# First attention of a two-layer decoder as one straight pipeline over 128 head pairs

### Which function is being tuned?

```python
q = (x @ Wq).reshape(b, n, H, DH)
k = (x @ Wk).reshape(b, n, H, DH)
v = (x @ Wv).reshape(b, n, H, DH)
bias = slope[:, None, None] * (pos[:, None] - pos[None, :])
scores = jnp.einsum('bihd,bjhd->bhij', q, k) * scale + bias[None]
scores = jnp.where(causal[None, None], scores, jnp.float32(-1e+30))
attn = jax.nn.softmax(scores, axis=-1)
out = jnp.einsum('bhij,bjhd->bihd', attn, v).reshape(b, n, H * DH)
return out @ Wo + bo
...
```

### What was edited?

The loop over batches becomes one unrolled run of slots over all 128 pairs. The value projection of a quarter of the columns is made for both token blocks at once, six products in every odd slot, and the product of probabilities and values is made for two pairs at once in every even slot, one slot later than before for the first of them. The output of a batch moves to slot 4 of the next batch, ahead of the values' products; the turn of its normalised rows moves to slot 0 of the batch after. `x_hi` and `x_lo` have two buffers each, so the copies to a "current" buffer are gone. The output's bias is added to `x` by GpSimd ahead of time. The raw weights' buffer is used again for the turned probabilities, now for four pairs' heads. Layer 1's attention loop is unrolled as well, with its body as it was.

```diff
-        psO = ph.ps("psO", [P, 512])
+        psO = ph.ps("psO", [P, 2, S])
...
-        next_hi = ph.sb("next_hi", [P, S], F32R)
-        next_lo = ph.sb("next_lo", [P, S], F32R)
-        cur_hi = ph.sb("cur_hi", [P, S], F32R)
-        cur_lo = ph.sb("cur_lo", [P, S], F32R)
+        x_hi = ph.sb("x_hi", [P, 2, S], F32R)
+        x_lo = ph.sb("x_lo", [P, 2, S], F32R)
...
+        UNITS = B * PAIRS
+        LN_IN_AT, OUTPUT_AT, LN_AT = 4, 4, 0
+        SLOTS = UNITS + OUTPUT_AT + 1
...
+            def values_in(c):
...
+                at = slice(q * S, (q + 1) * S)
+                for j in range(BT):
+                    rows, out = slice(j * P, (j + 1) * P), psM[:, j * S:(j + 1) * S]
+                    pe.matmul(out, x_hi[:, b % 2, rows], w_hi[:, 2, at], start=True, stop=False)
+                    pe.matmul(out, x_hi[:, b % 2, rows], w_lo[:, 2, at], start=False, stop=False)
+                    mm = pe.matmul(out, x_lo[:, b % 2, rows], w_hi[:, 2, at], start=False, stop=True)
                 mm.then_inc(v_done, 1)
...
+            def values(c):
+
+                pe.wait_ge(t_kept, 4 * c + 4)
+                pe.wait_ge(v_kept, c + 1)
+                pe.wait_ge(o_kept, c)
+                for u in (2 * c, 2 * c + 1):
+                    for j, lo, hi in ((0, 0, S), (1, P, S)):
+                        for k in range(2):
+                            h = 2 * (u % PAIRS) + k
+                            pt = probT[:, 2 * (u % 4) + k, 0:S] if j == 0 else probT[:, 2 * (u % 4) + k, S:CAUSAL]
+                            mm = pe.matmul(psO[k * DH0:(k + 1) * DH0, u % 2, lo:hi], v_sb[:, j, h * DH0:(h + 1) * DH0], pt,
+                                           start=(j == 0), stop=(j == 1), skip_group_check=True)
                 mm.then_inc(pv_done, 1)
...
+            for n in range(SLOTS):
+                b, p = divmod(n, PAIRS)
+                if live(n):
+                    scores(n)
+                if live(n - 2):
+                    turn(n - 2, 0)
+                if p == LN_IN_AT and b + 1 < B:
+                    pe.wait_ge(v_kept, 4 * b + 2)
+                    ln_in.turn(pe, b + 1, psM)
...
+                if live(n + 1):
+                    project(n + 1)
+                if live(n) and p % 2:
+                    values_in(n // 2)
+                if p == LN_AT and b >= 2:
+                    pe.wait_ge(v_kept, 4 * b)
+                    ln.turn(pe, b - 2, psM)
+                if live(n - 2):
+                    turn(n - 2, 1)
...
+                if p == OUTPUT_AT and b >= 1:
+                    output(b - 1)
+                if p % 2 == 0 and live(n - 4):
+                    values(n // 2 - 2)
...
+            for n in range(SLOTS):
+                b, p = divmod(n, PAIRS)
+                if live(n - 2):
+                    keep_t(n - 2, 0)
+                if p == LN_IN_AT and b + 1 < B:
+                    ln_in.keep(act, b + 1, psM[:, 0:S])
...
+                if live(n + 1):
+                    keep_a(n + 1)
+                if p == LN_AT and b >= 2:
+                    ln.keep(act, b - 2, psM[:, 0:S])
+                if live(n - 2):
+                    keep_t(n - 2, 1)
+                if p == LN_IN_AT and b + 1 < B:
+                    round_x(b + 1)
+                if live(n):
+                    exps(n)
...
+            def add_bias(b):
...
+                nc.gpsimd.tensor_tensor(rows, rows, g.bo[:], ALU.add).then_inc(x_biased, 1)
...
@@ -1586,7 +1540,7 @@
-            with eng.Fori(2, B - 1) as b:
+            for b in range(2, B - 1):
                 slots(b, True, True, lambda p, lag: True)
```

More of the change, by code:

```diff
@@ L188, in rounds_ahead @@
     slots(0, True, True, lambda p, lag: p >= lag)
-    with eng.Fori(1, B - 1) as b:
+    for b in range(1, B - 1):
         slots(b, True, True, lambda p, lag: True)
@@ L226, in layer0_attention @@
         o_sb = ph.sb("o", [P, PAIRS, S])
[L227 to L230, removed]
+        x_rounded = ph.sem("x_rounded")
+        x_split = ph.sem("x_split")
         w_rounded = ph.sem("w_rounded")
@@ L290, in _, with project, scores @@
             ln.start_turned(pe)
[L291 to L300, removed]
+            def project(u):
+                b, q = divmod(u, PAIRS)
+                if q == 0:
+                    pe.wait_ge(x_split, b + 1)
+                if u == 0:
                     pe.wait_ge(w_split, 2)
-                elif isinstance(b, int) and b == 0 and p == 2:
+                elif u == 2:
                     pe.wait_ge(w_split, 6)
[L304 to L309, removed]
+                pe.wait_ge(a_kept, u)
+                at = slice(q * P, (q + 1) * P)
                 for k in range(2):
-                    pe.matmul(psA[:, k, :], w_hi[:, k, at], hi[:], start=True, stop=False)
-                    pe.matmul(psA[:, k, :], w_lo[:, k, at], hi[:], start=False, stop=False)
-                    mm = pe.matmul(psA[:, k, :], w_hi[:, k, at], lo[:], start=False, stop=True)
+                    pe.matmul(psA[:, k, :], w_hi[:, k, at], x_hi[:, b % 2, :], start=True, stop=False)
+                    pe.matmul(psA[:, k, :], w_lo[:, k, at], x_hi[:, b % 2, :], start=False, stop=False)
+                    mm = pe.matmul(psA[:, k, :], w_hi[:, k, at], x_lo[:, b % 2, :], start=False, stop=True)
                 mm.then_inc(a_done, 1)
[L316 to L319, removed]
+            def scores(u):
+                pe.wait_ge(a_kept, u + 1)
+                if u >= 2:
+                    pe.wait_ge(exp_done, 4 * u - 4)
                 for i, lo, hi in blocks:
@@ L322, in scores @@
                         rows = slice(k * DH0, (k + 1) * DH0)
-                        mm = pe.matmul(psS[:, 2 * (p % 2) + k, lo:hi], qk_sb[rows, p % 2, 0, i * P:(i + 1) * P],
-                                       qk_sb[rows, p % 2, 1, 0:hi - lo], start=True, stop=True)
+                        mm = pe.matmul(psS[:, 2 * (u % 2) + k, lo:hi], qk_sb[rows, u % 2, 0, i * P:(i + 1) * P],
+                                       qk_sb[rows, u % 2, 1, 0:hi - lo], start=True, stop=True)
                         if i == 1:
@@ L326, in scores @@
                             mm.then_inc(s_done, 1)
-            def values_in(b, p, prep, has_unit):
-                if p == 4 and has_unit(p, 8):
-                    pe.wait_ge(y_used, b)
[L332 to L341, removed]
-                    pe.wait_ge(w_split, 3)
[L343 to L346, removed]
-                mm.then_inc(v_done, 1)
@@ L349, in values @@
[L349 to L360, removed]
+            def values_in(c):
+                b, q = divmod(c, 4)
+                if q == 0 and b >= 2:
+                    ln.wait_kept(pe, b - 1)
+                elif q == 2 and b >= 1:
+                    pe.wait_ge(y_used, b)
+                elif q == 2:
+                    ln_in.wait_kept(pe, 2)
+                else:
+                    pe.wait_ge(v_kept, c)
+                if c == 0:
+                    pe.wait_ge(w_split, 3)
+                at = slice(q * S, (q + 1) * S)
[4 more added lines that the diff above has]
+                    mm = pe.matmul(out, x_lo[:, b % 2, rows], w_hi[:, 2, at], start=False, stop=True)
+                mm.then_inc(v_done, 1)
@@ L361, in values, with turn @@
                 mm.then_inc(pv_done, 1)
[L363 to L367, removed]
+            def turn(u, k):
+                pe.wait_ge(norm_done[k], 2 * u + 2)
+                pe.wait_ge(t_kept, 2 * u + k)
                 for c in range(3):
-                    mm = pe.transpose(psT[:, c * P:(c + 1) * P], prob[:, 2 * (q % 4) + k, c * P:(c + 1) * P], g.ident[:])
+                    mm = pe.transpose(psT[:, c * P:(c + 1) * P], prob[:, 2 * (u % 4) + k, c * P:(c + 1) * P], g.ident[:])
@@ L370, in turn @@
                 mm.then_inc(t_done, 1)
             def output(b):
-                pe.wait_ge(o_kept, b * PAIRS)
-                if isinstance(b, int) and b == 1:
+                pe.wait_ge(o_kept, 4 * (b + 1))
+                if b + 2 < B:
+                    ln_in.wait_kept(pe, b + 3)
+                elif b + 1 < B:
+                    pe.wait_ge(v_kept, 4 * (b + 1) + 2)
+                else:
+                    ln.wait_kept(pe, b)
+                if b == 0:
                     pe.wait_ge(loaded["wo"], 16)
@@ L381, in output @@
                 mm.then_inc(y_done, 1)
[L383 to L394, removed]
             def turn_context(n):
@@ L408, in project_context @@
                 if n == 0:
[L409 removed]
+                    pe.wait_ge(exp_done, 4 * UNITS)
                 for k in range(2):
@@ L413, in project_context @@
                 mm.then_inc(cw_done, 1)
[L415 to L444, removed]
@@ L446, in _ @@
-            rounds_ahead(pe, first, slots)
+            pe.wait_ge(loaded["ident"], 16)
+            ln_in.turn(pe, 0, psM)
+            project(0)
+            for n in range(SLOTS):
[7 more added lines that the diff above has]
+                    ln_in.turn(pe, b + 1, psM)
```

(348 more changed lines are left out.)

41 lines of the change are left out of this document (14 added, 27 removed).

### What does the profiler show before the change?

How to read it: one execution, slowest core, us unless ns; L and a number is a source line. 1 busy time by engine, 2 the same in 40 slices (tenths; PEclk the granted TensorE clock), 3 DMA queues, 4 the chain that set the end, 5 groups by cost and what they waited for, 6 DMA issues and landing times. The chain is left out here.

```text
span 1568.3 us, 38755 instructions
## 1 busy us (share of the span) xinstructions
PE 1442.3 (92%) x11636; PEld 1105.3 (70%) x11683; DVE 1068.4 (68%) x3463; ACT 1011.0 (64%) x2667; POOL 503.4 (32%) x860
## 2 busy tenths in 40 slices
PE   7999999999999967789999978999899987999998
PEld 5777777777777745479999855555555556777697
DVE  6777677777777656566666547778777854774665
ACT  6888787888788726336666646666666654664454
POOL 4333233333233226223333131332233204552133
PEclk9999999999999989789999969999999997998999
DMA  7000000000000040101111110000000000000000
GB/s 218 2 0 0 0 0 0 0 0 0 0 0 0 1 168 28 48 14 48 49 48 47 37 56 8 14 13 11 10 13 13 7 1 1 2 1 1 1 27 27
DMA packets 33920, 35.90 MB, mean 23 GB/s; under 512 B 5440, under 2 KB 29504, under 8 KB 32944
## 3 DMA queue, kind: packets, MB, share of 16 engines
q1 hardware_dynamic: 29520, 26.02, 5.2%
q0 software_dynamic: 4320, 8.86, 2.2%
HBM read 26.01 MB, written 8.85 MB: 22 GB/s over the span
## 5 line engine op out<-in xcount | busy, mean ns | idle before, releaser
L672 POOL TENSOR_SCALAR a_prob<-a_prob,a_inv 128x128 f32<-128x128 f32 (+1 forms) x256 | 126.9, 507 | 336.2 <-DVE a_inv L548 336.2
L475 ACT ACTIVATE a_prob<-a_psS,a_low 128x128 f32<-128x128 f32 (+1 forms) x512 | 209.3, 428 | 0.9 <-DVE a_low L538 0.9
L538 DVE CUSTOM_DVE_ANT_0 a_psS<-a_psS,a_bias 128x128 f32<-128x128 f32 (+1 forms) x512 | 167.5, 388 | 42.8 <-PE a_psS L323 38.7
L1842 ACT ACTIVATE a_probT<-a_psZ 128x512 f32<-128x512 f32 x256 | 138.9, 594 | 74.8 <-PE a_psZ L1628 74.7
L1925 DVE TENSOR_REDUCE a_low<-a_psS 128x4 f32<-128x1024 f32 x128 | 156.2, 1221 | 26.8 <-PE a_psS L1628 25.6
L466 ACT COPY a_probT<-a_psT 128x384 f32<-128x384 f32 x256 | 122.9, 480 | 77.8 <-PE a_psT L369 69.3
L369 PE MATMUL a_psT<-ident,a_prob 128*128 128x128 f32 x768 | 132.8, 282 | 4.2 <-ACT a_probT L466 1.8
L323 PE MATMUL a_psS<-a_qk 64*128 64x128 f32 (+1 forms) x1024 | 119.3, 351 | 3.7 <-ACT a_qk L458 1.5
L1364 POOL DMA_INDIRECT ring_rows<-rows_dram,source x71 | 67.4, 950 | 169.2 <-PE e_psX L1451 121.4
L369 PEld LDWEIGHTS a_psT<-ident,a_prob 128*128 128x128 f32 x768 | 84.6, 140 | 46.0 <-issue 34.3
L359 PE MATMUL a_psO<-a_probT,a_v 128*64 128x256 f32 (+1 forms) x1024 | 111.5, 339 | 0.0
(11 more groups left out here) (375 smaller groups left out, 4124.7 us busy)
## 6 DMA issues: line engine op xcount, KB each, us to landing
sorted_out<-ctx SPq DMA_DIRECT2D x71, 64.0 KB, 1.6
in_lo<-in_gate_up SPq DMA_DIRECT2D x4, 1024.0 KB, 8.3
x<-in_x SPq DMA_DIRECT2D x8, 256.0 KB, 6.8
down<-in_down SPq DMA_DIRECT2D x1, 2048.0 KB, 16.3
rows_dram<-rows SPq DMA_DIRECT2D x8, 256.0 KB, 2.2
out<-x SPq DMA_DIRECT2D x8, 256.0 KB, 2.3
ring_rows<-rows_dram,source POOLq DMA_INDIRECT x71, 2.6
cw<-in_count_wide SPq DMA_DIRECT2D x1, 1024.0 KB, 4.9
```

The costliest lines, as they stand in the source:

```text
L475: nc.scalar.activation(prob[:, 2 * (p % 4) + k, lo:hi], psS[:, u, lo:hi], ACT.Exp, bias=low[:, u, i:i + 1], scale=-1.0, accum_out=total[:, ...
L538: nc.vector.tensor_tensor_reduce(psS[:, u, lo:hi], psS[:, u, lo:hi], bias0[:, 2 * p + k, lo:hi], 1.0, LEAST, ALU.add, ALU.min, low[:, u, i ...
L672: nc.gpsimd.tensor_scalar(w, w, inv[:, 2 * (q % 2) + 1, i:i + 1], 1.0, ALU.mult, ALU.mult).then_inc(norm_done[1], 1)
L1842: nc.scalar.activation(probT[:, (p + half + 1) % 2, 2 * half + c, :, :].rearrange("p j s -> p (j s)"), psZ[:, c, :], ACT.Exp, scale=-1.0). ...
```

### How fast was the old version?

| what | value |
|---|---|
| time, median of three runs (lowest, highest) | 1570.15 us (1568.83, 1571.79) |
| profiled execution, its span | 1570.1 us, 1568.3 us |
| busy in 200 to 300 us: PE, PEld, DVE, ACT, POOL | 98.47, 77.11, 73.08, 78.79, 33.39 us |
| one batch, scores of slot 0 to scores of slot 0 (275.95 to 309.48 us) | 33.53 us |
| of it, in slot 6: second turn waits for a copy by ScalarE | 0.39 us over the usual slot, beside a turn of 0.17 us |
| of it, in slot 7 and at the batch's end: stops around the turn of the output's rows | about 0.8 us |
| of it, output projection in slot 3 | 3.76 us (290.09 to 293.85) |
| from one product of a projection to the next | 0.12 us |

### What happened to the run time?

The edit cost 0.56% of the run time.

The changed kernel takes 1580.32 us (median of six runs, 1577.15 to 1581.71), the kernel before 1571.5 us in the same runs. The ratio is 1.0056, with a 95% interval of 1.0042 to 1.007: slower by about 9 us.

What follows compares the result with a forecast made beforehand. The prediction took a closed TensorE-ScalarE chain in the first attention as the bound: +1.2 us a batch, times 15 about +18, less about 2 us from unrolling layer 1's attention, giving 1586 us, range 1544 to 1602.

Steps and rivals of the forecast that it cites:

- The main chain: First attention: TensorE's 4.52 us and ScalarE's 3.25 us close a loop, 7.77 us per two pairs instead of 7.06.
- ScalarE's half: First attention, odd second turn to even one: 0.59 + 2.13 for copy and exponentials, 0.53 after the next copy; 3.25 us.
- One switch saved per two pairs: First attention, TensorE: values of two pairs made together save one switch of 0.17 us.
- The stops at the batch's end and the layer norm turns: First attention: stops of 1.2 us and, in even slots, two layer norm turns (0.4 us) drop out of the path.
- The net forecast of +1.2 us a batch: First attention, per batch: +2.8 us from the slower pairs, less the stops and layer norm turns that drop out.
- +18: First attention in total: +1.2 us per batch, times 15, about +18 us.
- unrolling: Layer 1's attention: unrolled loops may save about 2 us.
- The strongest way to the other side: First attention: ScalarE's chain shorter than read, TensorE alone sets 6.89 us per two pairs; about 1534 us; faster 0.27.

### Why was the prediction right, and which terms were mis-sized?

The prediction said that uneven slots would close a chain between TensorE and ScalarE, 7.77 us for two pairs instead of 7.06, and that this would outweigh the stops that the new order removes. That is the cause of the measured outcome. The kernel became 9 us slower: the first attention lost 20.0 us, and layer 1's attention, unrolled, gave 9.65 back. Two pairs took 7.76 us. With only the six value products of odd slots put behind the second turn instead of ahead of it, and the same work, the changed kernel went from 1580.3 to 1552.5 us.

- The main chain. All turned heads go through one PSUM bank. In the changed kernel ScalarE must copy the odd slot's second head, take four exponentials and copy the next first head before the even slot's second turn may start: 3.26 us measured, 3.25 forecast. TensorE then has this turn, values of two pairs, scores, a turn and twelve products ahead of the next odd second turn: 4.50 us measured, 4.52 forecast. Neither half is long by itself, but each engine waits while the other works.
- That ScalarE's half came out to 0.01 us is partly luck. Its parts measured 0.68, 1.97 and 0.61 us where 0.59, 2.13 and 0.53 were forecast. The 0.59 was the delay of a first head's copy, though the path holds the copy of a second head, which the trace of the kernel before shows at 0.69. The 2.13 ended at a copy for the layer norm and not at one of a turned head. The errors cancel.
- Cutting the path at another place confirms it: with the values of one pair in each slot the kernel took 1552.1 us, two pairs 7.27 us. With either cut the stop of 0.84 us ahead of the even second turn is under 0.2 us.
- One switch saved per two pairs, forecast at 0.17 us, was read rightly from the stops beside values and scores: values of two pairs take 1.45 us, where one pair took 0.80. But both pairs' values now lie on the path from the even second turn to the odd one, 0.65 us more than with one pair there. The Trainium skill, in "TensorEngine Tiling (Array Packing)", Key Properties, says that changing the tiling mode drains TensorE. The trace agrees: in a usual slot the weight loads stop for 0.17 us ahead of the values and of the scores, which use 64 columns or 64 rows, and for 0.33 us ahead of the turn behind the scores, but not from one product of a projection to the next, 0.12 us apart.
- The stops at the batch's end and the layer norm turns left the path as forecast: the even slot with the turn of the output's rows takes 4.67 us, like one without. The net forecast of +1.2 us a batch became +1.09 (34.61 against 33.52).
- The first attention lost 20.0 us where +18 was forecast, and this nearness is in part luck too. Fourteen steady batches make 15.2 us of it. The first batch adds 2.2 and the stretch from the last batch's first scores on 2.9, while the first scores come 0.4 us sooner; for these ends the sum had no term.
- The term that was mis-sized is unrolling: 2 us were forecast for layer 1's attention, and it gave 9.65. Its batches went from 22.4 to 21.8 us, thirteen times about 0.63, or 8.2 us; most of the rest lies behind its last scores. In the first attention unrolling was given no term of its own, but of the 1.2 us of stops counted there, 0.49 a batch go by unrolling alone: the kernel before, unrolled and nothing else, took 1552.5 us against 1570.2. This error is most of why 1580 came out and not 1586, and it hid the cost of the new order: against the unrolled old order that is 27.8 us.
- The strongest way to the other side, TensorE alone at 6.89 us for two pairs and 1534 us in total, needed a shorter chain at ScalarE. It did not come about. With the value products behind the second turn, both slots' second turns still wait 0.18 us for the bank, and 6.89 + 2 x 0.18 = 7.25 is near the 7.30 measured; two usual slots of the old order take 7.06. So the new order gains nothing that the runs can show even with the path cut: 1552.5 and 1552.1 us, where the old order, unrolled, took 1552.5.

How the 0.63 us of a layer 1 batch divide stays open. The waits of the kernel before, 960 to 1250 us, show one stop there that the profile gives no reason for, and after the change it is gone:

```profile
DVE a_qm L1934 <- issue: 4.7, 12, 0.4
```

That is 0.39 us each time, twelve times in 290 us. Whether the registers' arithmetic, the branch or the order of waits makes it was not tried, and the rest of the 0.63 us is not explained either.

### What carries over to other kernels?

Where two engines hand one buffer back and forth, add up the path from one hand-over to the next across both engines and over as many slots as the order repeats in; busy shares of 94% and 73% do not show that the loop is full. Moving work from one slot to the next leaves the sums alike and can still lengthen such a path, so put work that nobody waits for behind the hand-over, not ahead of it. When a change both reorders and unrolls, run the old order unrolled first, or the gain of one hides the loss of the other.

### What did the hardware show that I had not expected?

- The hardware loops of the kernel before cost 0.49 us a batch in the first attention and about 0.63 in layer 1's attention: unrolled and otherwise the same, the first took 6.7 us less and the second 9.2, of 17.7 in all. The unrolled kernel's instruction queue moved more (queue 8 of the profile's page: 0.74 MB before, 1.59 unrolled), and the batches became shorter, not longer. The Trainium skill, in "Runtime: NRT & Kernel Launch", Instruction fetch mechanics, says that sequential code is fetched ahead and that crossing a block is mostly hidden. The trace agrees: with the kernel before unrolled and nothing else changed, a batch of the first attention took 33.03 us against 33.52.
- Where a slot's second turn waited only for ScalarE's copy out of their common bank, it started 1.24 us after the first in the steady batches: in both slots with the value products behind the second turn, and in the even slots with one pair's values per slot. Nine products between the two turns, as in the kernel before, took 1.35 us and covered that. With six, TensorE stopped for 0.18 us there; twelve put the second turn 1.71 us after the first.
